# Tile-wise stores of the output weight and a new order of the prologue, of units 0 and 1 and of the last pair in a Flamingo block

**Trace summary.** How to read it: one execution, slowest core, us unless ns; L and a number is a source line. 1 busy time by engine, 2 the same in 40 slices (tenths; PEclk the granted TensorE clock), 3 DMA queues, 4 the chain that set the end, 5 groups by cost and what they waited for, 6 DMA issues and landing times.

```text
span 551.2 us, 8459 instructions
## 1 busy us (share of the span) xinstructions
PE 537.7 (98%) x3111; PEld 468.7 (85%) x3111; DVE 356.9 (65%) x701; ACT 265.3 (48%) x712; POOL 136.8 (25%) x199
## 2 busy tenths in 40 slices
PE   8988999999999999999999999999999999999997
PEld 7887988889988889988889988788888878888885
DVE  5775799977689977689967699678443422221122
ACT  3565477653477653477653587466343221111110
POOL 1001365533355533355432362310000000000000
PEclk9999999999999999999999999999999999999999
DMA  8996738886848776846745964422733102100001
GB/s 227 271 325 260 304 129 240 282 238 218 301 154 251 267 244 204 260 157 212 230 153 166 324 223 141 140 79 68 220 114 106 33 1 99 55 0 1 0 1 76
DMA packets 42454, 93.30 MB, mean 169 GB/s; under 512 B 4840, under 2 KB 15098, under 8 KB 41902
## 3 DMA queue, kind: packets, MB, share of 16 engines
q1 hardware_dynamic: 32510, 53.83, 30.2%
q10 hardware_dynamic: 6048, 22.02, 12.6%
q0 software_dynamic: 3856, 16.91, 9.2%
HBM read 73.75 MB, written 19.07 MB: 168 GB/s over the span
## 4 chain that ended last, share of the span: by engine, by line
PE 82%; DVE 8%; ACT 5%; DMA 2%; issue 1%; POOL 1%; SPq 0%; ACTq 0%; DVEq 0%
PE ps_ring L1081 19%; PE ps_ring L1052 12%; PE ps_ring L1189 11%; PE ps_scores L1052 10%; PE ps_ring L1176 8%; PE ps_scores L1156 6%; PE ps_pt L1229 5%; PE ps_ring L1229 5%; PE ps_pt L1164 4%; ACT probs L672 3%; DMA wo_scratch<-woT 1%; PE ps_ring L1135 1%; DVE pT L966 1%; DMA xin<-in_ctx_dram 1%; DVE q3T L778 1%
## 5 line engine op out<-in xcount | busy, mean ns | idle before, releaser
L542 POOL TENSOR_SCALAR probs<-probs,rsums 128x256 f32<-128x256 f32 x128 | 61.2, 493 | 97.7 <-DVE rsums L921 62.2
L1081 PE MATMUL ps_ring<-hT,wqT 128*128 128x256 f32 x576 | 76.9, 286 | 0.1
L1081 PEld LDWEIGHTS ps_ring<-hT,wqT 128*128 128x128 f32 x576 | 72.1, 191 | 1.9 <-DVE kT L777 0.6
L1189 PE MATMUL ps_ring<-woT,oT 128*128 128x512 f32 x288 | 71.3, 392 | 0.0
L1052 PE MATMUL ps_ring<-x2T,wgu 128*128 128x512 f32 (+1 forms) x288 | 68.0, 390 | 0.1
L563 POOL TENSOR_TENSOR dq_q<-dq_q,dq_t 128x688 f32<-128x688 f32 (+2 forms) x27 | 40.9, 1514 | 102.4 <-DVE dq_q L838 102.4
L1189 PEld LDWEIGHTS ps_ring<-woT,oT 128*128 128x128 f32 x288 | 53.6, 188 | 12.0
L1052 PEld LDWEIGHTS ps_ring<-x2T,wgu 128*128 128x128 f32 (+1 forms) x288 | 53.1, 186 | 11.9 <-DVE x2T L844 0.2
L672 ACT ACTIVATE probs<-ps_scores,negmax 128x256 f32<-128x256 f32 x128 | 58.4, 468 | 6.6 <-DVE negmax L916 6.4
L1052 PE MATMUL ps_scores<-x2T,wgu 128*128 128x512 f32 (+1 forms) x240 | 56.4, 390 | 0.0
L1052 PEld LDWEIGHTS ps_scores<-x2T,wgu 128*128 128x128 f32 (+1 forms) x240 | 44.3, 185 | 10.0
(11 more groups left out here) (117 smaller groups left out, 923.1 us busy)
## 6 DMA issues: line engine op xcount, KB each, us to landing
woT<-wo_scratch ACTq DMA_DIRECT2D x42, 512.0 KB, 4.9
wo_scratch<-woT SPq DMA_DIRECT2D x4, 1536.0 KB, 6.2
wgu_scratch<-dq_q SPq DMA_DIRECT2D x16, 344.0 KB, 3.7
st_gu<-wgu_scratch SPq DMA_DIRECT2D x20, 256.0 KB, 4.3
wo_raw<-in_L_xattn_Wo_dram SPq DMA_DIRECT2D x1, 3072.0 KB, 19.3
dq_q<-_L_ffn_gate_qweight_dram SPq DMA_DIRECT2D x8, 344.0 KB, 4.3
dq_q<-in_L_ffn_up_qweight_dram SPq DMA_DIRECT2D x8, 344.0 KB, 5.5
dq_q<-_L_ffn_down_qweight_dram SPq DMA_DIRECT2D x10, 256.0 KB, 3.4
```

The costliest lines, as they stand in the source:

```text
L542: op = nc.gpsimd.tensor_scalar(probs[:, u % 2, h], probs[:, u % 2, h], rsums[:, u % 2, h:h + 1], 1.0, ALU.mult, ALU.mult)
L1081: op = nc.tensor.matmul(dst, stationary(a, c), moving(b, c), start=(c == 0 and n == 0), stop=(c == DC - 1 and n == len(PASSES) - 1))
L1189: op = nc.tensor.matmul(bank, oT[:, u % 2, pa, j], woT[u // 2 % 2][:, j, pb], start=(j == 0 and n == 0), stop=(j == QT - 1 and n == len(PA ...
```

**Old kernel.**

- median of three runs: 552.88 us
- the profiled execution: 552.96 us, span 551.2 us
- TensorE matmul busy: 537.7 us, 98%
- VectorE busy: 356.9 us, 65%
- ScalarE busy: 265.3 us, 48%
- GpSimd busy: 136.8 us, 25%
- TensorE busy, 20 to 40 and 40 to 60 us: 17.8 and 17.0 us
- TensorE busy, 80 to 110 us: 30.0 us
- granted TensorE clock: 1.00

**Task.**

```python
# x, ctx: (8, 128, 512); 16 heads in 4 key/value groups, head size 96
h = layernorm(x)
hidden = concat([ctx, h], axis=1)
q, k, v = h @ Wq.T, hidden @ Wk.T, hidden @ Wv.T
attn = softmax(q @ k.T / sqrt(96))            # per head
x = x + tanh(g_xattn) * ((attn @ v) @ Wo.T)
h = layernorm(x)                               # FFN: 512 -> 1376 -> 512, 4-bit weights
x = x + tanh(g_ffn) * ((silu(h @ Wg) * (h @ Wu)) @ Wd)
```

**Change tried.** The four stores of three tiles become twelve of one tile each, issued in the order in which the tiles are made. ScalarE's wait ahead of o0 and of o3 becomes a wait ahead of each of o0 to o5, for the tile that it overwrites. In the prologue the projections Q0.2, Q1.1 and Q1.2 and both scores (S8, S9) with their exponentials take other places. In the pairs unit 0's output is copied out of its bank (new step F0) after P1, and P1 comes ahead of Q2.1. In the last pair `T0` and `T1` (normalisation for the feed-forward part) go from VectorE to GpSimd, and some steps change places.

```diff
 PRO_STEPS = """
-    i10 l a k0 i6 H2 H3 H0 H1 k1 i8 z K0 k2 y Z q0 K1 q1 K2 q2 Q0.0 v0 Q0.1 v1 Q0.2 v2 q3 S8 q4 q5 Q1.0 E8 R8
-    q6 q7 Q1.1 q8 q9 S9 q10 q11 E9 o6 o7 o8 t Q1.2 o9 o10 o11 o0 o1 o2 o3 o4 o5""".split()
+    i10 l a k0 i6 H2 H3 H0 H1 k1 i8 z K0 k2 y Z q0 K1 q1 K2 q2 Q0.0 v0 Q0.1 v1 q3 Q0.2 v2 q4 Q1.0 S8 q5 q6 Q1.1 E8
+    q7 q8 R8 Q1.2 q9 q10 q11 o6 o7 o8 S9 o9 o10 E9 o11 o0 t o1 o2 o3 o4 o5""".split()
 PAIR_STEPS = """
-    V0 D0 V1 R1 L V2 A V3
-    P0 Q2.0 S2 O0 E2 R2 Q2.1
-    P1 Q2.2 S3 D1 O1 E3 Y0 R3
+    L V0 R1 D0 V1 A V2 V3
+    P0 Q2.0 S2 E2 R2 O0 P1 F0 Q2.1
+    Q2.2 S3 D1 O1 E3 Y0 R3
...
 LAST_STEPS = """
-    V0 V1 R1 V2 N0 V3 N1
-    P0 Q2.0 S2 D0 O0 E2 R2 Q2.1
-    P1 Q2.2 S3 D1 O1 E3 Y0 R3 W0 T0
-    P2 Q3.0 Q3.1 Q3.2 S4 D2 O2 E4 Y1 R4
-    P3 X0 X1 S5 T1 O3 E5 Y2 R5 X2 X3
-    P4 S6 g0 O4 E6 Y3 R6 W1
-    P5 S7 u0 O5 E7 R7 Y4
+    V0 N0 R1 V1 D0 V2 N1 V3
+    P0 Q2.0 S2 E2 R2 O0 P1 F0 Q2.1
+    Q2.2 S3 D1 O1 E3 Y0 R3 W0 T0
+    P2 Q3.0 Q3.1 Q3.2 S4 D2 O2 E4 Y1 R4 T1
+    P3 X0 X1 S5 O3 E5 Y2 R5 X2 X3
+    P4 S6 E6 R6 g0 O4 Y3 W1
+    P5 S7 E7 R7 u0 O5 Y4
...
-            def store_wo(kv, done):
-                sp.wait_ge(ring_free, pro.done(f"o{kv * QT + QT - 1}"))
-                sp.dma_start(wo_scratch[kv], woT[kv % 2][:].bitcast(F32)).then_inc(done, 16)
+            def store_wo(job):
+                kv, j = int(job[1:]) // QT, int(job[1:]) % QT
+                sp.wait_ge(ring_free, pro.done(job))
+                done = wo_stored[kv * QT + j - 2 * QT] if kv >= 2 else wo_there[kv]
+                sp.dma_start(wo_scratch[kv, :, j], woT[kv % 2][:, j].bitcast(F32)).then_inc(done, 16)
...
-            for kv, stored in ((2, wo_stored[0]), (3, wo_stored[1]), (0, wo_there[0]), (1, wo_there[1])):
-                store_wo(kv, stored)
+            for job in wo_jobs:
+                store_wo(job)
...
+            def ffn_apply(k):                       # GpSimd, steps T0 and T1
+                pool.wait_ge(f_rstd, k + 1)
+                for m in range(2):
+                    rows, col = x1n[:, 2 * k + m], 2 * k + m
+                    op = nc.gpsimd.tensor_scalar(rows, rows, mv[:, col, 0:1], rstd[:, col:col + 1], ALU.subtract, ALU.mult)
+                op.then_inc(f_ln, 1)
...
-                        if kv < 2 and j == 0:
-                            act.wait_ge(wo_stored[kv], 16)
+                        if kv < 2:
+                            act.wait_ge(wo_stored[kv * QT + j], 16)
...
                 for step in steps:                  # ScalarE and VectorE
+                    if "F" + step[1:] in steps and step[0] == "O":
+                        continue
+                    if step[0] == "F":
+                        step = "O" + step[1:]
...
-                    elif step[0] == "T":            # VectorE
+                    elif step == "T2":
...
-                        pe.wait_ge(wo_there[kv % 2], i * 96 + (16, 16, 64, 64)[kv])
+                        pe.wait_ge(wo_there[kv % 2], i * 96 + (48, 48, 96, 96)[kv])
```

More of the change, by code:

```diff
@@ L283, in build @@
         small_in, gates_in = sem("small_in"), sem("gates_in")
-        wo_stored = [sem("wo_stored0"), sem("wo_stored1")]
+        wo_stored = [sem(f"wo_stored{n}") for n in range(2 * QT)]
         wo_there = [sem("wo_there0"), sem("wo_there1")]
@@ L386, in _ @@
             pro = Ring(-1)
-            def store_wo(kv, done):
-                sp.wait_ge(ring_free, pro.done(f"o{kv * QT + QT - 1}"))
-                sp.dma_start(wo_scratch[kv], woT[kv % 2][:].bitcast(F32)).then_inc(done, 16)
+            def store_wo(job):
[3 more added lines that the diff above has]
+                sp.dma_start(wo_scratch[kv, :, j], woT[kv % 2][:, j].bitcast(F32)).then_inc(done, 16)
+            wo_jobs = [job for job in pro.jobs if job[0] == "o"]
             def load_next_x(i):
@@ L583, in follow @@
                         ffn_power(n)
+                    elif step in ("T0", "T1"):
+                        ffn_apply(n)
             follow(-1)
```

**Estimate beforehand.** The prediction took TensorE, busy 98% of the span, to bound the kernel. From 552.9 us it took 3.2 us for the prologue and 0.4 for the pairs, giving 549.3 us, range 547.5 to 551.3.

**Outcome.** Run time stayed within half a per cent, down by 0.47%.

The changed kernel takes 550.76 us (median of 6 runs, 550.39 to 551.02), the one before 553.40 us beside it: ratio 0.9953, interval 0.9943 to 0.9963. It is 2.6 us faster.

What follows compares the result with a forecast made beforehand.

Steps and rivals of the forecast that it cites:

- TensorE bounds the kernel, and only its idle time can be won: Whole kernel: TensorE is busy 98% of the span, so the change can only win back its idle time or add some.
- The three-tile stores stop ScalarE, the ring of PSUM banks fills, and TensorE stops: 2.2 us to win: Prologue: ScalarE's waits for stores before o0 and o3 stop TensorE; 2.2 of its 2.5 and 0.4 us waits are won.
- The new order of the prologue wins about half of the other 2.1 us: Prologue: more tiles between the query projection and both scores win about half of the remaining 2.1 of 5.0 us waits.
- The pairs give 0.4 us: Pairs: copying the first attention output after P1 readies pT sooner, winning 0.4 of 2.4 us of waits.
- The last pair gives nothing: Last pair: moving two normalisations to GpSimd relieves VectorE, which does not set the end there; gain nothing.
- The way to the other side: Prologue and pairs: slow tile stores, late VectorE and ScalarE, a held bank give 554.5 us; chance of slower 0.07.

**Why the prediction held in the sum and missed in its terms.**

The main cause of the 2.6 us is that the output weight is stored, and waited for, tile by tile. With that part alone the kernel took 550.13 us against 553.32 (ratio 0.9941), the whole gain. The forecast was 549.3 us, within 547.5 to 551.3; 550.76 was measured. The forecast gain was 3.6 us and the measured one 2.6; that they lie so near is partly luck, as two terms missed upwards and two downwards.

**TensorE bounds the kernel, and only its idle time can be won.** This held. TensorE's busy time is 537.7 us before and 536.6 after; the waits moved.

**The three-tile stores stop ScalarE, the ring of PSUM banks fills, and TensorE stops: 2.2 us to win.** The mechanism was right, the size too small: 3.2 us for the tile-wise stores and waits alone, with every list of steps as before. From the first query projection to the first transposition of the probabilities TensorE took 37.54 us with them and 40.61 before, 3.1 us less. Its waits for the turned output weight fell from 2.9 to 0.3 us; the other 0.5 us stand in no wait that the trace lists. The forecast named both halves of the edit, a smaller store that is issued earlier and a wait for one tile alone, but did not weigh them. With tile-wise stores and the waits still in threes the kernel took 552.24 us, and the same stretch 39.60 us: the earlier issue and landing brought 1.0 us. A wait for each tile brought the other 2.1 us, though ScalarE stood still 4.45 us in all with it and 4.75 us without. The same total wait, spread as 0.44, 0.76, 1.29 and 1.96 us over four tiles, frees one bank at a time, and TensorE, which took 8.59 us for the four V projections, always had one. The DMA page of the Trainium skill (DMA: Bandwidth & Descriptors, "Rules for kernel authors") advises to issue a transfer early and wait on its semaphore late. The runs agree as to the wait: with the same stores, 550.13 us where each is waited for only ahead of the tile that overwrites it, and 552.24 us where three are waited for ahead of the first.

**The new order of the prologue wins about half of the other 2.1 us.** This step failed. With the order alone the kernel took 555.11 us, a little more than before; with the stores and the order together 550.19 us, the same as with the stores alone. The order does take away the 0.9 us wait of the first scores and the exponentials ahead of the store of o6, but the wait of 1.2 us for the turned query weight stays at 1.1, and a wait of 1.10 us comes into the transposes of the output weight, because the second exponentials now stand ahead of o11, the last of the six tiles that are made first.

**The pairs give 0.4 us.** The mechanism, turned probabilities (pT) ready sooner, was right, the size too small: TensorE's lead over the kernel before grows from 3.34 us at the second pair's K projection to 4.77 at the last pair's, 1.4 us. The three waits for pT that the two middle pairs had before, 0.24 + 0.44 + 0.43 = 1.1 us, are gone. The first pair, whose list kept its order, still has its wait of 0.43 us.

**The last pair gives nothing.** This step failed, and it is the largest miss: the new last pair costs about 2 us. With the old list of the last pair and all the rest changed the kernel took 548.87 us against 550.76 (ratios 0.9912 and 0.9953, whose intervals do not overlap). The forecast saw that VectorE would be relieved and did not price GpSimd: one normalisation of 128x512 takes it 2.07 us, where VectorE took 0.53 to 0.71 us, and the last two, 4.12 us, end 1.84 us too late for the transposition of their result (X2). The GPSIMD Engine Reference of the Trainium skill ("Engine selection") sends elementwise work to VectorE; on its remark that operations with one input run at roughly line rate on GpSimd, this trace differs, with a factor of 3 to 4 against VectorE. But the engine alone does not explain the result: with the normalisations back on VectorE and the new list kept the kernel took 551.29 us, since the last one then stood ahead of the next unit's pT, for which TensorE waited 1.50 us in the profiled execution. In the old list VectorE takes it after the maxima of unit 5's scores, where neither X2 nor pT waits for it. The old list with the normalisations on GpSimd was not run. By an estimate from the traces GpSimd would end the last two about 1.7 us too late for X2 there too (338.98 against 337.27 us). How the 2 us split between engine and list stays open.

**The way to the other side** (stores as late as before, slower scores, a held bank) did not come. The new order without tile-wise stores was slower, at 555.11 us, but in its profiled execution matmuls at half clock made 1.6 us of that; and the pairs, where a bank was to be held, gained.

The sum came out because an order worth nothing instead of 1.05 us and a last pair worth minus 2 instead of 0 were partly covered by stores and pairs worth about 1 us more than forecast each. By the medians the stores give 3.2 us, the order minus 0.1, the pairs 1.5 and the last pair minus 2.0: 2.6 us in all.

**What to carry to other kernels.**

When a copy engine must wait for transfers before it may overwrite a buffer, give each tile its own semaphore and its own wait: what counted here was that a bank of the ring came free each time that TensorE needed one, not how long the copy engine waited in all (4.45 against 4.75 us, for 2.1 us of the kernel's time). When work is moved to an engine that looks idle, price it on that engine from a row of the same form, and look at which consumer stands right behind it in program order. A change made of several parts should be undone part by part: here one part of four gave back 2 of 4.7 us.

**What the runs showed of the hardware.**

- A short stop of TensorE can cost more than itself. In the kernel with the new prologue order alone the granted clock fell, after a stop of 2.44 us, to 0.50 (1.2 GHz) for some three microseconds, and the 36 V matmuls took 8.11 instead of 6.54 us; with the normalisations back on VectorE it was, after stops of 0.80 and 1.50 us that lay 1.7 us apart, at 0.50 to 0.51 from 336 to 342 us. It does not follow each time: the profiled execution of before had a stop of 2.26 us, and that of after one of 1.84 us, at a granted clock of 1.00. TensorE: Matmul & The Clock Gate of the Trainium skill ("What's actually happening") names two states of the clock, 1.2 and 2.4 GHz; the one-microsecond stretches agree, with 0.50 or 1.00 but for those in which it changes.
- GpSimd took 2.07 us for a 128x512 float32 operation with two operands that differ by partition (subtract, then multiply), but 0.49 us for a 128x256 one with one such operand and a constant: 4.1 against 1.9 ns for each element of a partition.
